# Output weights in any of three PSUM work banks, with new instruction orders for every engine, in a latent-attention and gate kernel on eight cores

## The edit

`BANK_USES` is new: the sixteen output-weight results, before in `ps_gap` and `ps_y` only (eight each), now use `ps_gap` (6), `ps_y` (4: o 0, 7, 8, 13) and `ps_pv` (6). The lists of steps of SyncE, TensorE, ScalarE and VectorE are new; what each step does is unchanged, and GpSimd's list too. On TensorE, query weights 5 and 6, and output weights 6 and 7, now follow one another directly. The x tiles are loaded ahead of the query weights, and the first output weights (0) ahead of the gate's mask.

```diff
--- before.py
+++ after.py
@@ -86,19 +86,19 @@
 
 
 BANK_USES = [
-    [("x", 3), ("qt", 0), ("w", 3), ("q", 3), ("qt", 3), ("qt", 4), ("w", 6), ("pv", 4), ("q", 6), ("pv", 8),
-     ("turn", 2), ("w", 7), ("qt", 6), ("pv", 13), ("turn", 5), ("o", 0), ("pv", 15), ("turn", 6), ("o", 2), ("o", 4),
-     ("o", 6), ("o", 8), ("o", 11), ("pv", 24), ("o", 12), ("o", 14), ("z", 0), ("turn", 10), ("pv", 29), ("turn", 12),
-     ("pv", 30), ("turn", 14)],
-    [("x", 4), ("x", 6), ("w", 1), ("q", 1), ("x", 7), ("w", 4), ("w", 5), ("pv", 2), ("q", 5), ("turn", 0), ("pv", 7),
-     ("qt", 5), ("q", 7), ("pv", 12), ("qt", 7), ("o", 1), ("o", 3), ("o", 5), ("o", 7), ("pv", 20), ("o", 9),
-     ("o", 10), ("pv", 23), ("o", 13), ("o", 15), ("pv", 27)],
-    [("x", 1), ("x", 5), ("q", 0), ("qt", 2)],
-    [("x", 0), ("x", 2), ("w", 0), ("w", 2), ("q", 2), ("qt", 1), ("q", 4)],
+    [("x", 0), ("x", 1), ("q", 1), ("w", 4), ("q", 4), ("w", 5), ("qt", 4), ("q", 6), ("turn", 1), ("pv", 6),
+     ("turn", 2), ("pv", 10), ("qt", 6), ("qt", 7), ("turn", 5), ("o", 3), ("o", 5), ("o", 6), ("pv", 19), ("pv", 20),
+     ("o", 11), ("pv", 23), ("o", 12), ("o", 15), ("pv", 26), ("pv", 28), ("turn", 10), ("turn", 12), ("pv", 30),
+     ("turn", 13), ("turn", 14)],
+    [("x", 3), ("x", 5), ("q", 0), ("qt", 0), ("qt", 2), ("w", 6), ("q", 5), ("pv", 5), ("qt", 5), ("w", 7), ("pv", 9),
+     ("q", 7), ("pv", 11), ("turn", 4), ("pv", 14), ("o", 0), ("turn", 6), ("turn", 7), ("o", 7), ("o", 8), ("pv", 21),
+     ("pv", 22), ("pv", 25), ("o", 13), ("z", 0)],
+    [("x", 2), ("x", 6), ("w", 0), ("w", 2), ("q", 2), ("w", 3)],
+    [("x", 4), ("x", 7), ("w", 1), ("qt", 1), ("q", 3), ("qt", 3)],
     [],
-    [("pv", 0), ("pv", 1), ("pv", 3), ("pv", 5), ("turn", 1), ("pv", 6), ("turn", 3), ("pv", 9), ("pv", 10), ("pv", 11),
-     ("turn", 4), ("pv", 14), ("pv", 16), ("pv", 17), ("turn", 7), ("pv", 18), ("pv", 19), ("pv", 21), ("pv", 22),
-     ("pv", 25), ("turn", 8), ("turn", 9), ("pv", 26), ("pv", 28), ("turn", 11), ("turn", 13), ("pv", 31), ("turn", 15)],
+    [("pv", 0), ("pv", 1), ("pv", 2), ("pv", 3), ("pv", 4), ("turn", 0), ("pv", 7), ("pv", 8), ("turn", 3), ("pv", 12),
+     ("pv", 13), ("pv", 15), ("pv", 16), ("o", 1), ("o", 2), ("o", 4), ("pv", 17), ("pv", 18), ("o", 9), ("o", 10),
+     ("pv", 24), ("turn", 8), ("o", 14), ("turn", 9), ("pv", 27), ("turn", 11), ("pv", 29), ("pv", 31), ("turn", 15)],
 ]
 BANK_OF = {item: bank for bank, items in enumerate(BANK_USES) for item in items}
 
@@ -432,10 +432,10 @@
         def stored():
             sp.wait_ge(out_done, 32)
 
-        load_own(); load_key_weights(); load_x(0); load_x(1); load_x(2); load_query_weights(); load_own_tables(); load_x(3)
-        load_x(4); load_x(5); load_pack(0); load_key_rope(0); load_x(6); load_pack(1); load_pack(2); load_x(7)
-        load_key_rope(1); load_own_mask(); load_pack(3); load_pack(4); load_pack(5); load_pack(6); load_gate_rows()
-        load_pack(7); load_wo(1); load_gate_tables(); load_gate_zeros(); load_gate_weights(); load_gate_mask(); load_wo(0)
+        load_own(); load_key_weights(); load_x(0); load_x(1); load_x(2); load_x(3); load_x(4); load_query_weights()
+        load_x(5); load_x(6); load_own_tables(); load_pack(0); load_key_rope(0); load_x(7); load_pack(1); load_pack(2)
+        load_pack(3); load_pack(4); load_own_mask(); load_key_rope(1); load_pack(5); load_pack(6); load_pack(7); load_wo(1)
+        load_gate_tables(); load_gate_zeros(); load_gate_rows(); load_gate_weights(); load_wo(0); load_gate_mask()
         load_wo(2); load_wo(3); load_wo(4); load_wo(5); load_wo(6); load_wo(7); store(0); store(1); stored()
 
     @block.tensor
@@ -642,37 +642,38 @@
             for pair in range(NPAIRS - LAST_Y, NPAIRS):
                 output_product(pair, last_y[half], half_columns(half))
 
-        warm_up(2, 4); row_transposes(0); key_weight_transposes(); own_transposes(); row_transposes(1); key_product(0)
-        row_transposes(2); key_product(1); own_products(); key_product(2); row_transposes(3); row_transposes(4)
-        query_latent_transposes(); row_transposes(5); key_product(3); key_product(4); key_product(5); row_transposes(6)
-        query_weights(0); key_product(6); query_weights(1); queries(0); key_transposes(0); query_weights(2); queries(1)
-        query_transposes(0); queries(2); row_transposes(7); query_transposes(1); key_product(7); query_weights(3)
-        query_weights(4); scores(0); query_transposes(2); queries(3); scores(1); queries(4); scores(2); prob_transposes(0)
-        query_transposes(3); scores(3); query_weights(5); prob_transposes(1); weighted_latents(0); scores(4)
-        prob_transposes(2); prob_transposes(3); key_transposes(1); scores(5); query_transposes(4); weighted_latents(1)
-        scores(6); prob_transposes(4); weighted_latents(2); query_weights(6); scores(7); scores(8); weighted_latents(3)
-        weighted_latents(4); prob_transposes(5); queries(5); prob_transposes(6); prob_transposes(7); scores(9)
-        weighted_latents(5); queries(6); attended_transpose(0); attended_transpose(1); scores(10); prob_transposes(8)
-        weighted_latents(6); weighted_latents(7); scores(11); weighted_latents(8); prob_transposes(9); attended_transpose(2)
-        attended_transpose(3); scores(12); prob_transposes(10); query_transposes(5); weighted_latents(9); query_weights(7)
-        weighted_latents(10); scores(13); prob_transposes(11); query_transposes(6); scores(14); prob_transposes(12)
-        queries(7); scores(15); scores(16); weighted_latents(11); weighted_latents(12); prob_transposes(13)
-        attended_transpose(4); query_transposes(7); scores(17); weighted_latents(13); scores(18); prob_transposes(14)
-        attended_transpose(5); scores(19); prob_transposes(15); output_weights(0); prob_transposes(16); weighted_latents(14)
-        weighted_latents(15); prob_transposes(17); scores(20); scores(21); prob_transposes(18); attended_transpose(6)
-        scores(22); prob_transposes(19); weighted_latents(16); output_weights(1); weighted_latents(17); scores(23)
-        attended_transpose(7); scores(24); output_weights(2); weighted_latents(18); prob_transposes(20); scores(25)
-        prob_transposes(21); scores(26); weighted_latents(19); output_weights(3); prob_transposes(22); scores(27)
-        weighted_latents(20); output_weights(4); prob_transposes(23); scores(28); scores(29); prob_transposes(24)
-        output_weights(5); weighted_latents(21); prob_transposes(25); scores(30); weighted_latents(22); weighted_latents(23)
-        weighted_latents(24); weighted_latents(25); output_weights(6); prob_transposes(26); attended_transpose(8)
-        scores(31); output_weights(7); prob_transposes(27); attended_transpose(9); gate_product(); prob_transposes(28)
-        weighted_latents(26); weighted_latents(27); weighted_latents(28); prob_transposes(29); attended_transpose(10)
-        attended_transpose(11); output_product(0); output_product(1); prob_transposes(30); weighted_latents(29)
-        output_product(2); attended_transpose(12); attended_transpose(13); prob_transposes(31); output_product(3)
-        output_product(4); weighted_latents(30); weighted_latents(31); output_product(5); attended_transpose(14)
-        attended_transpose(15); output_product(6); output_product(7); output_product(8); output_product(9)
-        output_product(10); output_product(11); output_product(12); output_product(13); last_products(0); last_products(1)
+        warm_up(2, 4); key_weight_transposes(); row_transposes(0); own_transposes(); key_product(0); row_transposes(1)
+        row_transposes(2); row_transposes(3); key_product(1); key_product(2); row_transposes(4); own_products()
+        row_transposes(5); row_transposes(6); key_product(3); key_product(4); key_product(5); query_weights(0)
+        row_transposes(7); key_product(6); query_latent_transposes(); key_product(7); query_weights(1); queries(0)
+        query_weights(2); queries(1); query_transposes(0); queries(2); query_transposes(1); key_transposes(0)
+        query_weights(3); query_weights(4); scores(0); query_transposes(2); scores(1); queries(3); scores(2); queries(4)
+        prob_transposes(0); query_transposes(3); scores(3); query_weights(5); query_weights(6); prob_transposes(1)
+        scores(4); weighted_latents(0); prob_transposes(2); key_transposes(1); scores(5); prob_transposes(3)
+        query_transposes(4); weighted_latents(1); scores(6); queries(5); prob_transposes(4); weighted_latents(2); scores(7)
+        scores(8); weighted_latents(3); prob_transposes(5); queries(6); scores(9); prob_transposes(6); prob_transposes(7)
+        weighted_latents(4); weighted_latents(5); scores(10); attended_transpose(0); query_transposes(5)
+        attended_transpose(1); prob_transposes(8); scores(11); weighted_latents(6); query_weights(7); weighted_latents(7)
```

(89 more changed lines are left out.)

62 lines of the change are left out of this document (4 added, 58 removed).

## The computation

```python
xn = layernorm(x)                                     # x: 1024 x 512
q  = rms_norm(xn @ wq_a.T, q_norm_w) @ wq_b.T         # 512 -> 192 -> 32 heads x (128 + 64), rope on the 64
kv = xn @ wkv_a.T                                     # 512 -> 64 latent + 64 rope
kv_up = rms_norm(kv_c, kv_norm_w) @ wkv_b.T           # 64 -> 32 heads x (128 key + 128 value)
scores = (q_nope @ k_nope.T + q_pe @ k_pe.T) / sqrt(192), causal
out = softmax(scores) @ v @ wo.T                      # 32 x 128 -> 512
W_deq = (W_q - zeros) * scales * scale2 * mask        # 512 x 512, groups of 16
g = silu(xn @ W_deq.T + bias)
return x + out * g
```

## The kernel as it stood

| | before |
|---|---|
| median of 3 runs | 140.25 us (140.11 to 141.48) |
| the profiled execution | 139.63 us |
| its span, slowest core (all cores) | 137.8 us (137.1 to 137.8) |
| TensorE matmul busy | 131.3 us, 95% |
| TensorE weight load busy | 101.7 us, 74% |
| VectorE, ScalarE busy | 100.9 us, 73%; 102.7 us, 74% |
| GpSimd busy | 43.3 us, 31% |
| granted TensorE clock | 0.993 to 1.000 |
| HBM read | 23.95 MB |

### Its profile

The page is one execution under the profiler, slowest core; times in us unless marked ns, Lnnn a source line. Parts: engine busy times, 40 slices in busy tenths (PEclk is TensorE's granted clock), DMA queues, the critical chain, the costliest instruction groups (busy, mean ns, idle before and its releaser), DMA issues.

```text
span 137.8 us, 3504 instructions; the slowest of 8 cores (137.1 to 137.8 us)
## 1 busy us (share of the span) xinstructions
PE 131.3 (95%) x1272; PEld 101.7 (74%) x1272; DVE 100.9 (73%) x272; ACT 102.7 (74%) x260; POOL 43.3 (31%) x59
## 2 busy tenths in 40 slices
PE   5999999999999999999999999999999999999980
PEld 1589987687788789898898685595559544988870
DVE  0702989889999998798999859889878396563053
ACT  4053964889999889998779989898998659754500
POOL 4000097278990706021000008930890030300000
PEclk9999999999999999999999999999999999999998
DMA  3899999972409999999300081787999600000002
GB/s 95 241 273 335 336 327 314 226 248 52 184 5 264 271 316 295 335 328 333 152 10 0 13 275 58 177 286 235 292 256 265 213 0 0 0 0 5 0 0 78
DMA packets 5489, 24.44 MB, mean 177 GB/s; under 512 B 608, under 2 KB 1376, under 8 KB 3936
## 3 DMA queue, kind: packets, MB, share of 16 engines
q1 hardware_dynamic: 5472, 24.22, 57.4%
HBM read 23.95 MB, written 0.26 MB: 176 GB/s over the span
## 4 chain that ended last, share of the span: by engine, by line
PE 75%; ACT 8%; DVE 6%; DMA 5%; issue 3%; POOL 0%; POOLq 0%; DVEq 0%; ACTq 0%
PE ps_t L556 10%; PE ps_long L585 6%; DMA wo_raw<-wo_t 5%; PE ps_gap L496 5%; PE ps_y L496 4%; PE ps_long L445 4%; PE ps_long L447 4%; PE ps_long L446 4%; PE ps_t L613 3%; PE ps_gap L503 2%; PE ps_y L445 2%; PE ps_y L447 2%; PE ps_y L446 2%; PE ps_t L616 1%; PE ps_short L445 1%
## 5 line engine op out<-in xcount | busy, mean ns | idle before, releaser
L917 DVE TENSOR_TENSOR pt_lo_long<-ps_t,pt_hi_long 128x512 f16<-128x512 f32 (+3 forms) x32 | 17.4, 585 | 2.7 <-ACT pt_hi_long L752 2.5
L902 DVE CUSTOM_DVE_ANT_0 sm_long<-ps_long,causal 128x1024 f32<-128x1024 f32 (+3 forms) x16 | 16.3, 1021 | 2.0 <-PE ps_long L447 1.8
L741 ACT ACTIVATE p_long<-sm_long,row_min 128x1024 f32<-128x1024 f32 (+3 forms) x16 | 16.0, 1001 | 1.0 <-DVE row_min L902 1.0
L752 ACT CAST pt_hi_long<-ps_t 128x512 f16<-128x512 f32 (+3 forms) x32 | 14.6, 512 | 1.1 <-PE ps_t L556 0.9
L556 PE MATMUL ps_t<-ident,p_long 128*128 128x128 f32 x104 | 14.2, 275 | 0.0
L1103 POOL TENSOR_TENSOR b_lo<-pack,b_hi 128x256 fp32r<-128x256 f32 x8 | 5.9, 741 | 25.6 <-ACT b_hi L717 25.3
L1124 POOL TENSOR_TENSOR x_t<-x_t,gate_zero 128x512 f32<-128x512 f32 x4 | 5.1, 1285 | 26.5 <-ACT x_t L767 26.5
L556 PEld LDWEIGHTS ps_t<-ident,p_long 128*128 128x128 f32 x104 | 11.6, 140 | 2.1 <-issue 1.6
L445 PE MATMUL ps_long<-k_hi,q_hi 128*128 128x512 f32 (+2 forms) x32 | 12.3, 384 | 0.1
L447 PE MATMUL ps_long<-k_hi,q_lo 128*128 128x512 f32 (+2 forms) x32 | 11.2, 352 | 0.0
L446 PE MATMUL ps_long<-k_lo,q_hi 128*128 128x512 f32 (+2 forms) x32 | 11.2, 351 | 0.0
(11 more groups left out here) (317 smaller groups left out, 396.8 us busy)
## 6 DMA issues: line engine op xcount, KB each, us to landing
wo_raw<-wo_t SPq DMA_DIRECT2D x8, 1152.0 KB, 6.9
pack<-q_pack SPq DMA_DIRECT2D x8, 768.0 KB, 7.3
wo_raw<-x SPq DMA_DIRECT2D x8, 256.0 KB, 7.7
gate_scale<-w_scale SPq DMA_DIRECT2D x1, 1024.0 KB, 13.6
gate_zero<-w_zero SPq DMA_DIRECT2D x1, 1024.0 KB, 16.5
x_t<-w_int SPq DMA_DIRECT2D x1, 1024.0 KB, 18.8
x_t<-w_mask SPq DMA_DIRECT2D x1, 1024.0 KB, 22.1
rope_k<-gate_rows SPq DMA_DIRECT2D x1, 512.0 KB, 4.6
```

What stands on the lines that cost most here:

```text
L741: act.activation(probs[:, 0:width], masked[:, 0:width], ACT.Exp, scale=-1.0, bias=row_min[:, u:u + 1], accum_out=row_sum[:, u:u + 1]).then ...
L752: act.copy(hi[:, c * BANK:c * BANK + width], ps_t[k % 2][:, 0:width]).then_inc(pt_hi, 1)
L902: dve.tensor_tensor_reduce(masked[:, 0:width], ps[:, start:start + width], causal[:, S - width:S], -SCALE, -MASKED, ALU.add, ALU.min, row_ ...
L917: dve.tensor_tensor(lo[:, cols], ps_t[k % 2][:, 0:width], hi[:, cols], ALU.subtract).then_inc(pt_done, 1)
```

## Timing with the edit

New time over old: 1.0049, so close to no change.

| | before | after |
|---|---|---|
| median of 21 runs | 140.43 us | 141.13 us |
| ratio, with its 95% interval | | 1.0049 (1.0030 to 1.0068) |
| the profiled execution | 139.63 us | 141.13 us |
| its span, slowest core (all cores) | 137.8 us (137.1 to 137.8) | 139.3 us (138.1 to 139.3) |

A forecast was written before the change was run, and what follows sets the result against it. TensorE was taken to bound the kernel: 140.25 - 0.45 (entries) - 0.4 (waits gone) + 0.3 (new waits) = 139.7 us, range 138.6 to 141.0 us; faster by over 1% 0.17, within 1% 0.69, slower by over 1% 0.14.

The forecast's parts named there:

- What bounds the kernel: Whole span: TensorE bounds where the change acts, busy 131.3 of 137.8 us, without a gap from 90 to 100 us.
- The entries: Half-array blocks on TensorE: joining output weights 6 and 7, query weights 5 and 6 saves about 0.3 + 0.15 = 0.45 us.
- The waits at output weights: Output weights 6 (0.16 us, bank) and 7 (0.28 us, transfer): second wait goes, most of the first too; 0.4 us less.
- The new waits: TensorE, no place named: some 0.3 us of new short waits, since every engine's order is new.
- the strongest case on the other side: Lagging ScalarE and VectorE or late weight packs give TensorE 1.5 us of gaps, ending at 141.5 us; slower by over 1% 0.14.
- the transpose banks: Two banks through which, with two score-buffer sets, ScalarE and VectorE reach TensorE; lag of 0.3 to 0.5 us in few units.
- The weight packs near 20 us: Other side's case: later weight packs arrive late near 20 us because x tiles go ahead; part of 1.5 us of gaps.

## Review

### Why the prediction was wrong

The prediction was a small gain, 139.7 us, from fewer entries into half-array tiles (0.45 us) and two waits at output weights taken away (0.4 us), against 0.3 us of new waits. The kernel became 0.5% slower (140.43 to 141.13 us, ratio 1.0049, 1.0030 to 1.0068). The median lies 0.13 us above the range of 138.6 to 141.0 us.

**What bounds the kernel: right.** TensorE was busy 95% of the span, and its busy time did not grow (131.3 to 129.3 us). All that was lost was lost as waits of TensorE.

**The entries: right in sum, not in the split.** The forecast was 0.3 us for the joined pair of output-weight blocks and 0.15 us for the query-weight pair. Each pair gave the same: the first block became 0.10 us shorter and the second 0.05 us (output weights 1.87 to 1.77 and 1.82 us, query weights 0.85 to 0.75 and 0.80 us), and some 0.1 us more lies in the step in front of the entry that is gone (weighted latents 2 takes 0.36 us to the next start in front of a half-array block and 0.26 us in front of scores). That makes some 0.5 us for both pairs, an estimate, against 0.45 us; that the split missed and the sum came out is luck. The page "TensorEngine Tiling (Array Packing)" of the Trainium skill, section "Key Properties", says that a change of tiling mode drains TensorE. The rows agree in so far as time is lost around each such change, some 0.25 us, by the same estimate, for the pair of changes that one joining saves; that a drain takes it, no row shows.

**The waits at output weights: half right.** The wait of 0.16 us for a bank stood in all eight cores and went. The wait of 0.28 us for the transfer stood in one core of eight, the profiled one; it was no property of the kernel. The stretch from scores 30 to output weights 7 became 0.54 us shorter in all, the joined blocks 6 and 7 included.

**The new waits: the step that failed.** It was put at 0.3 us, and at 1.5 us only as the strongest case on the other side. TensorE's timeline after has 0.8 us at the core's own rows, 0.2 us at scores 0, 0.7 us at scores 1, 0.5 us at scores 5 and 0.26 us near 61 us. That sums to 2.5 us; the gains and slack in between pay for part, and at the last product TensorE is 1.29 us late in the profiled executions (0.7 us by the medians, as the profiled execution of the kernel before was its quickest). Set against the gains that came, some 0.5 us of joined blocks and 0.16 us at the bank, a loss of 0.7 us means that the new waits cost some 1.4 us net, an estimate, where 0.3 us was put. Nor did they come where the other side's case looked for them, at the transpose banks: the two largest behind the start stand at the single bank for short scores.

**The main cause of the measured outcome: the new order of the lists up to the first scores.** With those lists (and their loads and banks) put back and all else of the change kept, TensorE ends 0.32 us late instead of 1.29 us, and the time is 1.0010 of the kernel before (0.9981 to 1.0038) instead of 1.0049. The intervals of the two ratios overlap; the spans and the traces part the two. The span of the median core, as the median over each kernel's runs, is 137.9 us before, 138.7 us after and 138.15 us with those lists put back. From the start of query weights 3 to the last pairs' second halves TensorE needs 103.06 us in the kernel before, 103.81 us in the kernel after and 103.16 us with the old start put back: 0.65 of 0.75 us are the start's. Nearly all of it stands in two places. Scores 0 begin 1.55 us behind query weights 3 in every kernel with the old order there and 1.81 us in every kernel with the new one (medians of cores), 0.26 us lost; and the wait at scores 5 is 0.53 us instead of 0.18 us (medians of cores), 0.35 us lost. The first steps alone, up to x tile 2, explain none of it: with them put back that stretch takes 103.80 us, and what TensorE gained in front of it (0.31 us at the end) isn't clear of the differences between executions.

The rows show how the start reaches so far. The new order does x tile 7 and key product 7 before the queries, and turns the keys behind queries 2 instead of between queries 0 and 1. So ScalarE begins to write the rows of query 2 at 29.7 us instead of 27.3 us, GpSimd, whose fixed list has them ahead of query weights 3, starts on these at 32.8 us instead of 30.5 us, and the keys are ready at 32.3 us instead of 28.9 us. GpSimd's and VectorE's timelines after (the columns are start us, us, engine and line, operation), where the first two show the rows of query 2 and the low part of query weights 3, the third the keys' low part:

```profile
30.50 0.73 POOL L1116 TENSOR_TENSOR rot_a<-q_row,rows_own 128x256 f32<-128x256 f32 x1 [2.76 <-issue]
...
32.80 0.73 POOL L1106 TENSOR_TENSOR b_lo<-pack,b_hi 128x256 fp32r<-128x256 f32 x1
```

```profile
31.52 0.74 DVE L1037 SCALAR_TENSOR_TENSOR k_lo<-ps_short,rows_own,k_hi 128x512 fp32r<-128x512 f32 x1
```

and the same three steps in the kernel before:

```profile
28.15 0.72 POOL L1113 TENSOR_TENSOR rot_a<-q_row,rows_own 128x256 f32<-128x256 f32 x1 [3.08 <-issue]
...
30.46 0.73 POOL L1103 TENSOR_TENSOR b_lo<-pack,b_hi 128x256 fp32r<-128x256 f32 x1
```

```profile
28.16 0.74 DVE L1035 SCALAR_TENSOR_TENSOR k_lo<-ps_short,rows_own,k_hi 128x512 fp32r<-128x512 f32 x1
```

On these two cores TensorE starts query weights 3 at 30.60 us instead of 29.64 us, 1.0 us late, and the steps that prepare the next queries and the keys are 2.3 and 3.4 us late. The keys are what scores 0 wait for. The late GpSimd is what scores 5 wait for, by way of VectorE. In front of the masking that frees the short score bank, VectorE scales the turned part of the second half of the keys, with both inputs and the result in SBUF. VectorE and GpSimd in the kernel after:

```profile
40.54 0.94 DVE L1032 TENSOR_TENSOR sm_long<-sm_long,k_scale 128x256 f32<-128x256 f32 x1
```

```profile
40.46 0.73 POOL L1117 TENSOR_TENSOR rot_b<-q_row,rows_own 128x256 f32<-128x256 f32 x1
```

and with the old start put back:

```profile
40.30 0.60 DVE L1029 TENSOR_TENSOR sm_long<-sm_long,k_scale 128x256 f32<-128x256 f32 x1
```

```profile
39.88 0.74 POOL L1115 TENSOR_TENSOR rot_b<-q_row,rows_own 128x256 f32<-128x256 f32 x1
```

VectorE comes to this step 8.1 us behind the start of scores 0 in both kernels. In both it ends 0.28 us after this GpSimd instruction. With the new start GpSimd begins the instruction with it, at most 0.1 us ahead, with the old one 0.4 us ahead, so the step lasts 0.93 to 0.98 us in the eight cores instead of 0.59 to 0.62 us, and the masking of scores 4 ends 0.37 us later behind scores 0 (11.36 instead of 10.99 us). That is the longer wait at scores 5. The chain is read from the traces and its numbers add up; which move of the start matters most wasn't tried one by one.

**What the rest of the change did: nothing, in sum.** With the old start put back, TensorE loses 0.10 us from scores 0 to the end. A wait of 0.67 us at scores 1, which the new order puts directly behind the query transposes while VectorE is still at scores 0, and smaller ones are paid back by the joined blocks and the late stretch. Here the expected gain went.

**The weight packs near 20 us**, which the other side's case expected late: no part of the loss. In the profile after no core waits for a pack there. Waits of 0.4 to 1.4 us for one stood in some cores of kernels with the old start, and of 0.2 to 0.5 us in some cores of other kernels with the new one.

**Mending single waits failed, twice.** With the first steps of three engines put back in part, the wait for the own rows became one of 0.38 us for ScalarE, and TensorE ended as late as in the kernel after (1.27 and 1.29 us). With queries 3 and 4 put ahead of scores 1 and 2 and one masking moved, the time rose to 1.0166 of the kernel before: queries 4 waited 1.38 us for weights which VectorE's list had behind scores 1. A wait seen on TensorE says that its list and the others' don't fit there, and not which of them to move.

### What to carry to other kernels

Where a full engine is fed by lists of steps on several engines, a new order is worth its saved work less the waits of a few tenths of a microsecond that it makes, and these are of the same size here: some 0.5 us saved by joined blocks, 2.5 us of new waits. Cost such a change at the hand-over between stages, step by step: for the first steps of the new stage, when does the slowest of the feeding engines reach them in its own list, and did anything that the bound engine had to spare stand in front of it before. Change one stretch of all lists at a time and measure it, since exchanges in five places cost 1.6% here, and a late stretch cut at points that didn't match between TensorE's list and the others' 6%. And look at the seam of such a cut: a bank that passes between two results which neither whole kernel has next to each other makes a wait of its own. A difference of some tenths of a microsecond at the start is read better from the distance between two later points of the trace than from the time at which they are reached.

### What the runs showed of the hardware that was not expected

A wait on the full engine in the first third need not be absorbed by anything behind: in the kernel before with steps exchanged in five places TensorE stays 2.69 to 2.72 us late from 42 to 109 us of the kernel before's time. A VectorE instruction with its inputs and its result in SBUF lasted until a GpSimd instruction beside it was over: the same 128x256 step took 0.59 to 0.62 us with the old start put back and 0.93 to 0.98 us in the kernel after, and ended 0.28 us after the GpSimd instruction in all sixteen cores. In the kernel before with steps exchanged in five places, where it met GpSimd's work for 0.22 us alone, it took 0.42 us.

Where TensorE waited some 2 us at a time, late in the span, in the kernel with only the late stretch new, its granted clock in the table by stretch was 0.83 from 100 to 110 us and 0.94 from 110 to 120 us (means between the levels of 2.4 and 1.2 GHz), and four half-array matmuls took 1.53 us instead of 1.08 us; so a part of the 6% of that kernel is clock and not waiting. In the stretches of the kernel after that hold its waits of 0.2 to 1.4 us it was 1.00, and also from 40 to 50 us in the kernel before with the exchanges, where TensorE waited 1.50 us.
